# A graph layer on one core: the opening loaded in tiles and chunks, with one weight turned on TensorE

## The edit

Group 0 of x is loaded and turned by tiles of 128 rows, in the order 1, 2 and 3, and (last) 0. W and wq are loaded as whole chunks of 128 rows, one transfer each. wq is transposed on TensorE against an identity that GpSimd makes, into the PSUM banks of M. wk is loaded in four blocks of four transfers. TensorE issues v of tiles 1, 2 and 3 unit by unit (tile, chunk), with the transposes of wq in between, then M bank by bank, then z of group 0, whose first chunk waits for M's split chunk by chunk.

```diff
-    w_rows = weight.rearrange("(q b e) d -> q e b d", q=C, e=Q)
+    wk_cols = wk.rearrange("(t j a) (q f) -> j q a t f", j=C, a=Q, f=P)
+    w_rows = weight.rearrange("(q b e) d -> b q e d", q=C, e=Q)
+    wq_rows = wq.rearrange("(q b e) d -> b q e d", q=C, e=Q)
...
+        WK_SLOTS = (1, 2, 3, 1)
+        FIRST_UNITS = ((1, 0), (1, 1), (2, 0), (2, 1), (3, 0), (3, 1), (1, 2), (2, 2), (3, 2), (1, 3), (2, 3), (3, 3))
+        TURN_WQ_AFTER = (3, 2)
...
-            load_quads(x_quads[:], x_cols[0], x_quads_loaded)
-            load_quads(w_raw, w_rows, w_loaded)
-            load_quads(wk_quads, wk_cols, wk_loaded)
-            load_quads(wq_quads, wq_cols, wq_loaded)
+            load_tiles(1, 1, x_tile1_loaded)
+            sp.dma_start(w_raw[:, 0], w_rows[0]).then_inc(w_loaded[0], 16)
+            load_tiles(2, 3, x_tiles23_loaded)
+            for c in range(1, C):
+                sp.dma_start(w_raw[:, c], w_rows[c]).then_inc(w_loaded[c], 16)
+            for c in range(C):
+                sp.dma_start(wq_raw[:, c], wq_rows[c]).then_inc(wq_loaded[c], 16)
+            for c in range(C):
+                load_quads(wk_quads[:, C * c:C * c + C], wk_cols[c], wk_loaded[c])
+            load_tiles(0, 0, x_tile0_loaded)
...
-                    sp.wait_ge(turned, 2 if first else halves_before(g) + 2)
+                    if first:
+                        sp.wait_ge(tile_turned, R)
+                    else:
+                        sp.wait_ge(turned, halves_before(g) + 2)
...
+            def turn_wq(j):
+
+                pe.wait_ge(wq_loaded[j], 16)
+                for b in range(C):
+                    mm = nc.tensor.transpose(m_banks[j][:, b * P:(b + 1) * P],
+                                             wq_raw[:, j].rearrange("p (o b) -> p b o", b=C)[:, b], identity[:])
+                mm.then_inc(wq_turned, 1)
...
-            v_tile(0, FIRST_TILES[1])
-            for h in range(2):
-                pe.wait_ge(turned_low, 4 + 2 * h)
-                for j in range(C):
-                    mm = split_product(m_banks[j], lambda c, s: wkT[:, c, s, j * P:(j + 1) * P],
-                                       lambda c, s: wqT[:, c, s, :], chunks=range(h * H, (h + 1) * H))
-                    if h == 1:
-                        mm.then_inc(m_ready, 1)
-            v_tile(0, FIRST_TILES[2])
-            pe.wait_ge(m_low, C)
+                if c == C - 1:
+                    mm.then_inc(v_ready, 1)
+                if (r, c) == TURN_WQ_AFTER:
+                    pe.wait_ge(identity_ready, 2)
+                    for j in range(C):
+                        turn_wq(j)
+            pe.wait_ge(wq_low, C)
+            for j in range(C):
+                pe.wait_ge(wk_low, j + 1)
+                split_product(m_banks[j], lambda c, s: wkT[:, c, s, j * P:(j + 1) * P],
+                              lambda c, s: wqT[:, c, s, :]).then_inc(m_ready, 1)
+            pe.wait_ge(tile_low, R)
...
-                    z_chunk(slot, i)
+                    if first and i == 0:
+                        for c in range(C):
+                            pe.wait_ge(m_low, c + 1)
+                            mm = split_product(product[0][:], lambda c, s: m_split[:, c, s, 0:P],
+                                               lambda c, s: xT[:, 0, c, s, :], chunks=[c])
+                        mm.then_inc(z_ready, 1)
+                    else:
+                        z_chunk(slot, i)
...
+            turn_tile(1, x_tile1_loaded)
+            tile_part(1, 0)
+            w_part(0)
+            turn_tile(2, x_tiles23_loaded)
+            turn_tile(3, x_tiles23_loaded)
+            w_part(1)
+            tile_part(2, 1)
+            tile_part(3, 2)
+            turn_wk(0)
+            for j in range(C):
+                wq_part(j)
+            wk_part(0)
+            turn_wk(1)
             v_part(0, FIRST_TILES[0], 0)
+            wk_part(1)
+            turn_wk(2)
             v_part(0, FIRST_TILES[1], 1)
+            wk_part(2)
+            turn_wk(3)
+            v_part(0, FIRST_TILES[2], 2)
+            wk_part(3)
+            turn_tile(0, x_tile0_loaded)
+            tile_part(0, 3)
             for j in range(C):
                 m_part(j)
-            v_part(0, FIRST_TILES[2], 2)
```

More of the change, by code:

```diff
@@ L56, in gnn_layer @@
     x_cols = x.rearrange("(g b) (k a) (q f) -> g q a (b k) f", b=GB, a=Q, f=P)
-    wq_cols = wq.rearrange("(k a) (q f) -> q a k f", a=Q, f=P)
-    wk_cols = wk.rearrange("(k a) (q f) -> q a k f", a=Q, f=P)
-    w_rows = weight.rearrange("(q b e) d -> q e b d", q=C, e=Q)
+    wk_cols = wk.rearrange("(t j a) (q f) -> j q a t f", j=C, a=Q, f=P)
+    w_rows = weight.rearrange("(q b e) d -> b q e d", q=C, e=Q)
+    wq_rows = wq.rearrange("(q b e) d -> b q e d", q=C, e=Q)
     adj_blocks = adj.rearrange("(r t) (k a) (h c) -> t h k a r c", t=TB, a=Q, c=Q)
@@ L85, in gnn_layer @@
         wk_quads = y[:, 0].rearrange("p r (s f) -> p (r s) f", f=P)
-        wq_quads = y[:, 1].rearrange("p r (s f) -> p (r s) f", f=P)
+        wq_raw = y[:, 1]
         wkT, wqT = xT[:, 1], zT[:]
+        tileT = halfT[:].rearrange("p h b n -> p (h b n)").rearrange("p (r b n) -> p r b n", r=R, n=P)
+        identity = sb("identity", [P, P])
         adj_sb = sb("adj_sb", [P, G * R, N], I32)
@@ L111, in gnn_layer @@
         attended = [ctx.enter_context(nc.psum_tensor(f"attended{i}", [P, D], F32)) for i in range(2)]
-        x_quads_loaded, wk_loaded, wq_loaded = sem("x_quads_loaded"), sem("wk_loaded"), sem("wq_loaded")
-        w_loaded, adj_loaded = sem("w_loaded"), sem("adj_loaded")
+        x_quads_loaded, adj_loaded = sem("x_quads_loaded"), sem("adj_loaded")
+        x_tile1_loaded, x_tiles23_loaded, x_tile0_loaded = sem("x_tile1_loaded"), sem("x_tiles23_loaded"), sem("x_tile0_loaded")
+        w_loaded = [sem(f"w_loaded{c}") for c in range(4)]
+        wq_loaded = [sem(f"wq_loaded{j}") for j in range(4)]
+        wk_loaded = [sem(f"wk_loaded{j}") for j in range(4)]
+        identity_ready = sem("identity_ready")
+        tile_turned, tile_high, tile_low = sem("tile_turned"), sem("tile_high"), sem("tile_low")
+        wq_turned, wq_high, wq_low = sem("wq_turned"), sem("wq_high"), sem("wq_low")
+        wk_turned, wk_high, wk_low = sem("wk_turned"), sem("wk_high"), sem("wk_low")
         x_loaded = [sem("x_loaded0"), sem("x_loaded1")]
@@ L138, in gnn_layer @@
         normalised = sem("normalised")
-        WEIGHT_HALVES = ((0, wk_quads, wk_loaded, wkT), (0, wq_quads, wq_loaded, wqT),
-                         (1, wk_quads, wk_loaded, wkT), (1, wq_quads, wq_loaded, wqT))
         def halves_before(g):
-            return len(WEIGHT_HALVES) + 2 * g
+            return 2 * g - 2
         FIRST_TILES = (1, 2, 3, 0)
+        WK_SLOTS = (1, 2, 3, 1)
+        FIRST_UNITS = ((1, 0), (1, 1), (2, 0), (2, 1), (3, 0), (3, 1), (1, 2), (2, 2), (3, 2), (1, 3), (2, 3), (3, 3))
+        TURN_WQ_AFTER = (3, 2)
         m_banks = [raw_logits[:, 0:2].rearrange("p r s n -> p (r s n)"),
@@ L174, in _, with load_tiles @@
                 sp.sem_inc(stored[slot], 16)
-            load_quads(x_quads[:], x_cols[0], x_quads_loaded)
-            load_quads(w_raw, w_rows, w_loaded)
-            load_quads(wk_quads, wk_cols, wk_loaded)
-            load_quads(wq_quads, wq_cols, wq_loaded)
+            def load_tiles(first, last, loaded):
+                blocks_of = slice(first * C, (last + 1) * C)
+                load_quads(x_quads[:, blocks_of], x_cols[0, :, :, blocks_of], loaded)
+            load_tiles(1, 1, x_tile1_loaded)
[8 more added lines that the diff above has]
+            load_tiles(0, 0, x_tile0_loaded)
             for t in range(TB):
@@ L253, in attend @@
                 mm.then_inc(out_ready, 1)
-            r = FIRST_TILES[0]
-            for c in range(C):
-                pe.wait_ge(turned_low, c // H + 1)
+            def turn_wq(j):
[4 more added lines that the diff above has]
+                mm.then_inc(wq_turned, 1)
+            for r, c in FIRST_UNITS:
+                if c == 0:
+                    pe.wait_ge(tile_low, r)
                 if c < H:
@@ L263, in _ @@
                                    lambda c, s: w_split[:, c, s, :], chunks=[c])
-            mm.then_inc(v_ready, 1)
-            v_tile(0, FIRST_TILES[1])
-            for h in range(2):
-                pe.wait_ge(turned_low, 4 + 2 * h)
-                for j in range(C):
-                    mm = split_product(m_banks[j], lambda c, s: wkT[:, c, s, j * P:(j + 1) * P],
-                                       lambda c, s: wqT[:, c, s, :], chunks=range(h * H, (h + 1) * H))
-                    if h == 1:
-                        mm.then_inc(m_ready, 1)
-            v_tile(0, FIRST_TILES[2])
-            pe.wait_ge(m_low, C)
+                if c == C - 1:
[10 more added lines that the diff above has]
+            pe.wait_ge(tile_low, R)
             def step(g, half, slot, first=False, last=False):
@@ L304, in turn_high, with tile_part, wq_part, wk_part @@
```

(73 more changed lines are left out.)

## The computation

```
output = x @ weight;  q = x @ wq;  k = x @ wk          # x (128, 64, 512), the weights (512, 512), f32
alpha  = einsum('bno,bmo->bnm', q, k)
alpha  = softmax(max(alpha, 0) * (adj != 0), axis=1)
out    = layernorm(x + einsum('bnm,bmo->bno', alpha, output))
```

## Where the time went without the edit

| what | us |
|---|---|
| time, median of 3 (lowest to highest) | 497.45 (497.19 to 498.16) |
| span of the profiled execution | 494.8 |
| PE busy | 467.6 (95%) |
| DVE busy | 298.8 (60%) |
| ACT busy | 182.0 (37%) |
| POOL busy | 104.8 (21%) |

### Profiler output for the unedited kernel

How to read it: one execution, slowest core, us unless ns; L and a number is a source line. 1 busy time by engine, 2 the same in 40 slices (tenths; PEclk the granted TensorE clock), 3 DMA queues, 4 the chain that set the end, 5 groups by cost and what they waited for, 6 DMA issues and landing times.

```text
span 494.8 us, 6546 instructions
## 1 busy us (share of the span) xinstructions
PE 467.6 (95%) x2288; PEld 394.2 (80%) x2288; DVE 298.8 (60%) x564; ACT 182.0 (37%) x285; POOL 104.8 (21%) x116
## 2 busy tenths in 40 slices
PE   0699999999999999999999999999999999999992
PEld 0478878888888888888888888888888888888881
DVE  2564495656567575656658565656757565665654
ACT  1433244333423534343333433342353434333143
POOL 1201231230405031130503122040503113050013
PEclk9989999999999999999999999999999999999997
DMA  9993605527090723609081542709072451905022
GB/s 190 203 194 93 170 2 131 126 73 182 0 254 0 168 86 101 154 36 219 0 207 47 139 115 72 182 0 254 0 166 88 112 142 38 216 0 172 0 87 85
DMA packets 72057, 55.70 MB, mean 113 GB/s; under 512 B 18288, under 2 KB 55152, under 8 KB 72048
## 3 DMA queue, kind: packets, MB, share of 16 engines
q1 hardware_dynamic: 72048, 55.58, 45.8%
HBM read 38.80 MB, written 16.78 MB: 112 GB/s over the span
## 4 chain that ended last, share of the span: by engine, by line
PE 91%; SPq 3%; DVE 2%; DMA 2%; POOL 1%; issue 1%; ACT 1%; POOLq 0%; DVEq 0%; ACTq 0%
PE product L215 69%; PE raw_logits L234 9%; PE attended L251 8%; PE raw_logits L236 3%; SPq L171 3%; DMA y<-in_L_gnn_wq 2%; PE raw_logits L215 1%; PE attended L215 1%; POOL rstd L586 0%; DVE y L426 0%; DVE zT L400 0%; ACT zT L304 0%; ACT y L322 0%; POOL mean_rstd L589 0%; DVE blocks L487 0%
## 5 line engine op out<-in xcount | busy, mean ns | idle before, releaser
L215 PE MATMUL product<-w_split,xT 128*128 128x512 f32 x768 | 183.5, 394 | 14.2 <-DVE w_split L406 13.9
L215 PE MATMUL product<-xT,m_split 128*128 128x512 f32 x768 | 181.7, 389 | 0.0
L215 PEld LDWEIGHTS product<-w_split,xT 128*128 128x128 f32 x768 | 144.0, 189 | 44.9 <-issue 15.1
L215 PEld LDWEIGHTS product<-xT,m_split 128*128 128x128 f32 x768 | 144.1, 188 | 29.9
L577 POOL TENSOR_TENSOR xT<-halfT,xT 128x1024 fp32r<-128x1024 f32 x30 | 72.1, 2404 | 307.1 <-ACT xT L304 307.1
L406 DVE TENSOR_TENSOR v<-product,v 128x512 fp32r<-128x512 f32 x64 | 44.2, 692 | 99.3 <-ACT v L319 98.8
L315 ACT CAST zT<-product 128x512 fp32r<-128x512 f32 x64 | 37.6, 589 | 136.6 <-PE product L215 136.6
L406 DVE TENSOR_TENSOR zT<-product,zT 128x512 fp32r<-128x512 f32 x64 | 43.7, 682 | 62.7 <-ACT zT L315 62.6
L322 ACT ACTIVATE y<-y,shift,rstd 128x512 f32<-128x512 f32 x64 | 47.2, 805 | 51.4 <-POOL shift L592 51.4
L319 ACT CAST v<-product 128x512 fp32r<-128x512 f32 x64 | 37.2, 583 | 73.1 <-PE product L215 73.1
L234 PE MATMUL raw_logits<-xT,zT 128*128 128x256 f32 x256 | 60.0, 331 | 0.0
(11 more groups left out here) (39 smaller groups left out, 150.3 us busy)
## 6 DMA issues: line engine op xcount, KB each, us to landing
x_quads<-in_x SPq DMA_DIRECT2D x64, 256.0 KB, 6.4
x_sb<-in_x SPq DMA_DIRECT2D x16, 1024.0 KB, 8.7
out<-y SPq DMA_DIRECT2D x15, 1024.0 KB, 5.4
adj_sb<-in_adj SPq DMA_DIRECT2D x8, 256.0 KB, 4.7
x_sb<-in_L_gnn_weight SPq DMA_DIRECT2D x4, 256.0 KB, 6.9
y<-in_L_gnn_wk SPq DMA_DIRECT2D x4, 256.0 KB, 9.7
y<-in_L_gnn_wq SPq DMA_DIRECT2D x4, 256.0 KB, 7.5
out<-y SPq DMA_DIRECT2D x4, 256.0 KB, 2.0
```

The lines of the kernel that those rows point to most:

```text
L215: mm = nc.tensor.matmul(bank, stationary(c, s), moving(c, t), start=(c == 0 and s == t), stop=(c == C - 1 and s == LOW))
```

## Timing with the edit

Slower: a run takes 1.1% more time than it did.

The changed kernel takes 503.22 us (median of 4, 502.87 to 504.30) against 497.77 us: a ratio of 1.0108, with a 95% interval of 1.0095 to 1.0120. It is 5.45 us slower. The forecast was 491.5 us, faster, in a range of 488.8 to 494.8.

A forecast was written before the change was run, and what follows sets the result against it. TensorE, busy for 95% of the span, was taken as the bound except at the beginning; z starting 6.3 us earlier, less 0 to 1 us for the next x, gave 491.5 us, with 8 in 10 between 488.8 and 494.8.

The forecast's parts named there:

- the term for the transfers: Opening loads: DMAs deliver some 220 GB/s from the start, so wq and wk's first block are in at 16.5 to 17.5 us.
- expected at 22: Start of the weight product (M): VectorE turns wk's first block, then does five subtractions, 3.5 us, so it starts at 22.
- the forecast's 34.5: First z chunk: the weight product ends at 34.5 us and z starts at about then.
- The first product, expected at 8 us: Opening: first tile in at 5 us, its preparation and that of W's first chunk done at 8; TensorE starts six microseconds earlier.
- the way to slower: Issue queue: 20 more transfers at 0.45 us, 9 in all, delay adjacency and next x: 499 us; slower overall had chance 0.07.
- The gain that was forecast: Whole kernel: z starts 6.3 us earlier and all behind it moves along, giving 491.5 us; chance of faster 0.88.
- 0 to 1 forecast: Next group's x, queued behind the adjacency, comes at 36 to 38 when VectorE will want it: may cost 0 to 1 us.
- the 1.5 us put down for a falling clock: Weight product: 1.5 us added to its 48 matmuls' 11.0 for a clock that falls again as in 25 to 30 (0.66).
- the reasoning on TensorE, VectorE and the order of the pieces: Opening: TensorE starts at 8, transposes fit before 22, VectorE turns wk's block before its subtractions, z starts at about 34.5.

## Afterwards

### Why the prediction was wrong

**The main cause: a whole-chunk transfer used 4 of the 16 DMA engines.** The forecast was 491.5 us; the kernel took 503.2, against 497.8 before. A chunk is 128 rows of a weight, one row of 2 KB for each partition, and its source is walked as 4 x 32 x 512 elements; the old loads had 32 as the slowest dimension (W 32 x 4 x 512, wq 32 x 16 x 128). With W alone put into the chunk form in the kernel before, the same four transfers of 256 KB in the same order, it took 505.5 us instead of 497.4. With W and wq put back into transfers of 32 partitions in the changed kernel, as many and at the same places, it took 493.7. The DMA share and rate step with the slowest dimension, for the same 2 KB packets: 0.13 and 51 GB/s at 2, 0.26 and 102 GB/s at 4, 1.08 and 226 GB/s at 32. The packets of 4 bytes in the traces say the same: 16 for a transfer whose slowest dimension is 32, 4 for a whole chunk, 2 for half a chunk. The Trainium skill states this in "DMA: Bandwidth & Descriptors", section "Why a DMA increments its semaphore by 16 and not by 1": the number of engines is the largest k of at most 16 that divides the slowest dimension, other than size 1, of both access patterns. These shares and counts agree with k = 2 and k = 4.

**The step that failed** was the term for the transfers: that the DMAs deliver some 220 GB/s from the start, so that wq and wk's first block are in at 16.5 to 17.5 us. It took a rate measured on the old shapes and gave it to transfers of another shape. Measured were 102 GB/s between 15 and 20 us; the last chunk of wq came at 31.5 and wk's first block at 32.5. The product of wk and wq (M), expected at 22, started at 36.8, and all of the loss arose before the first z chunk, at 48.1 instead of the forecast's 34.5.

**The first product, expected at 8 us, came at 11.34**, for the same reason: W's first chunk arrived at 9.85. With each chunk of W in four transfers of 32 partitions it started at 7.63. That estimate was right once the shape was.

**What was priced as the way to slower was not what made it slower, but it exists.** The forecast's strongest way to slower was the issue of 20 more transfers, at 0.45 us each. In the changed kernel it was not what ended the waits: with the same number of transfers and the shape mended it was 3.7 us faster than before. When every chunk of W and wq was split in four, with 24 transfers more, issue did become the limit: 64 KB per 0.47 us is 139 GB/s, the next group's x came late, TensorE waited 2.2 us, and the time was 497.85, no gain at all.

**The gain that was forecast was there under the slow loads.** With each chunk of W in four transfers of 32 partitions, and wq in four such transfers, the kernel took 492.56 us against 498.10, inside the forecast range. The first z chunk was 5.4 us earlier (6.3 forecast), and the next group's x, late behind the adjacency, cost 1.5 us (0 to 1 forecast). That it came so close is in part luck, for two errors partly cancelled: the product for M started at 24.4, not at 22, because wk's first block, behind the longer queue of issues, was in only at 20.1; and the 1.5 us put down for a falling clock were not needed, since its 48 matmuls took 11.0 us at a granted clock of 1.00. Whole chunks at the full rate, as the forecast had them, were not to be had in any run here; this kernel has 12 transfers more. So the reasoning on TensorE, VectorE and the order of the pieces held to within some 2.5 us; one assumption on the transfers reversed the sign.

**The clock** was a small term and followed from the waits. In the changed kernel the granted clock was 0.50 between 30 and 35 us, the lower of the two levels (1.2 of 2.4 GHz), after TensorE had waited three times for wq; the nine matmuls of v behind the turns of wq took 4.19 us there, against 2.32 at a granted clock of 1.00 in the kernel that took 492.56 us. Nearly all of these 1.9 us were hidden: when the nine were done, at 36.45, TensorE still waited 0.33 us for VectorE, which had been at work on wq and wk's first block since that block landed at 32.5. On the path the low clock was seen in the product for M, whose first 24 matmuls took 6.08 us against 5.70.

### What to carry to other kernels

A transfer's bytes and packet size do not tell its rate: look at the slowest dimension of both sides (here the source's was the small one), and read the DMA share beside the GB/s. Here a share of 0.13 or 0.26, near 2/16 or 4/16, beside a stalled issuing queue went with 2 or 4 engines. Splitting such a transfer so that 32 partitions are slowest restored the rate, but each small transfer cost the issuing queue 0.47 us, so split only what is needed early (here W) and leave the rest large. When a change alters the shape of a load, don't carry the old rate over to it.

### What the runs showed that I had not expected

- The rate of a transfer fell in proportion to its slowest dimension: 51 GB/s at 2 and 102 GB/s at 4, for 2 KB packets, thus 25.5 GB/s for an engine. With all engines at work the whole moved 213 to 226 GB/s, 13 to 14 per engine, so few engines each went faster than in the crowd: the median 2 KB packet took 0.084 us with 2 or 4 engines at work and 0.159 us with all of them (the changed kernel with the shape mended, 10 to 15 us). Why was not tried.
- A few slow transfers held up the ones queued behind them that would use all engines. In the kernel before with W in chunks, issuing the first three quads of wk took 0.97, 5.39 and 3.24 us (0.43, 0.63 and 0.49 in the kernel before as it was), and the DMA share over 10 to 22 us was 0.49, against 1.22.
- The order of VectorE's work, with wk's first block ahead of wq's subtractions, was not tried by itself. In the kernel that took 492.56 us VectorE waited 7.3 us for that block, and TensorE then waited 1.24 us before the product for M, so no more than that was to be had from it at that point.
